# Earlier steps in the queues of an attention and mixture-of-experts kernel, and its first scores by matmuls of 512 columns

## The chip, the cores and the metric

One core of a Trainium2 chip runs the whole kernel in one launch. The metric is the device time of that launch in microseconds (us), as a median over several runs. TensorE (PE) multiplies, VectorE (DVE), ScalarE (ACT) and GpSimd (POOL) work on rows, SyncE (SP) issues most of the DMAs. Each engine has a queue of its own and takes it strictly in the order in which the code was written; between engines only semaphores count.

## The reference

A transformer layer with modulation, on 32 batches of 256 tokens of 128 features:

```python
h = _layernorm(x, axis=-1) * (1 + ca) + sa
x = x + ga * _L0_attn_ref(h, Wq, bq, Wk, bk, Wv, bv)
h = _layernorm(x, axis=-1) * (1 + cb) + sb
x = x + gb * _L0_ffn_ref(h, w_gate, W1, b1, W2, b2)

# attention: 16 heads of 8 features, window of 128
q = (x @ Wq.T + bq).reshape(b, H, s, D)
mask = (j >= i - W_SIZE) & (j < i + W_SIZE)
qk = jnp.einsum('bhid,bhjd->bhij', q, k)
scores = jnp.where(mask, qk, 0.0) * scale
out = jnp.einsum('bhij,bhjd->bhid', jax.nn.softmax(scores, axis=-1), v)

# ffn: 8 experts, the best 2 of each token
gate = jax.nn.softmax(flat_x @ w_gate.T, axis=-1)
h = jax.nn.gelu(jnp.einsum('td,edh->teh', flat_x, W1) + b1, approximate=False)
out = jnp.einsum('ted,te->td', jnp.einsum('teh,ehd->ted', h, W2) + b2, cw)
```

Masked pairs have a score of zero, not minus infinity, so the softmax has to know their number and the sum of their values.

## The kernel before

**Attention.** A chunk `T` is two batches; there are 16. A chunk has 8 slots (`s` = 0 to 7), and a slot handles one group of 4 heads. All engines walk through the same list of slots (`over_groups`), 128 of them and 15 more in which the pipeline runs dry; what is written in `slot(it, g)` for one engine is that engine's queue. In slot G, PE computes the first scores of group G: `scores(h)` for h = 0 to 3, each into one of two PSUM banks, `pS1a` and `pS1b`. For each h it is two matmuls of 256 columns, one for each block of 128 queries (L1399), and one of 256 columns that adds the mask (L1402). DVE takes the row maxima from the bank (`maxima`, L993) and so frees it. The maxima go with the minus sign into `nshift`, PE adds them to the queries (L1450, L1453), ACT copies the result to `q_shift` (L1238), and in the next slot `shifted_scores` (L1414) computes the scores again, transposed and shifted, for ACT's exponentials (L1233). POOL zeroes what lies outside the window (L702, L704), PE weighs the values (L1435) one slot later.

**What a chunk needs first.** Beside these groups the slots of chunk T prepare the next chunks. x of chunk T+3 is loaded in slot 4 (L422, `x_in`), its layer statistics are taken by DVE at the end of slot 5 (L822, `layer_stats`), POOL takes the power in slot 7 (L631), DVE forms `mean_off` in slot 0 of the next chunk (L832, `layer_offset`), ACT normalises, PE projects to queries and keys in slots 4 and 5, ACT writes them to `flat` (L1186) in slots 5 and 6. From there they go through DRAM: SP writes `flats` (L449), reads `compact` (L456, slots 7 and 0), ACT rounds to `high` (L1192, `round_high`, keys in slot 0, queries in slot 2), DVE takes the remainder `low` (L848, `remainder`, at the end of slots 1 and 3), SP writes `images` (L469, slots 2 and 4), reads the keys `k_diag` (L477, slot 4) and the queries `q_pack` (L484, slot 5). The values are read back to `v_slot` in pieces of 8 numbers (L443, `load_v`, slot 4).

**After attention** POOL scatters the rows of each batch to its experts' regions (L724), DVE makes a table of the expert steps, and 72 steps of 256 rows follow: SP loads the rows (L589, `xs`), PE does two layers (L1549, L1567), POOL scatters the results (L786, `y_token`). A step may write its scatter addresses `dest` (L1132) only when an earlier scatter has landed. SP also loads, ahead of tiles 4 to 71, what the last stage needs: `fin_x` (L596, 16 loads) and `fin_gb` (L601, in two halves, stored where `probs` lay).

## Time and profile before

| what | value |
|---|---|
| median of 3 runs | 1182.74 us (1179.04 to 1188.64) |
| profiled execution, device time | 1185.57 us |
| its span, first to last instruction | 1183.6 us |
| mean granted clock of TensorE | 0.937 |
| busy in the span: PE, DVE, ACT, POOL | 86%, 61%, 58%, 60% |

Attention takes the span up to about 803 us, the emptying of the pipeline and the table up to 840, the expert steps up to about 1140, the last stage the rest. The rows that the prediction uses come from the timeline (start, duration, engine, line, operation, output and input, count, and in brackets the idle time just before and what ended it), from the groups of instructions by line, and from the table of windows. SPq is SP's queue issuing a DMA; the duration there is that of issuing. PEclk is the clock granted to TensorE as a share of 2.4 GHz.

### The profile page before, as it was taken

The numbers are of one execution on the slowest core, as the hardware profiler recorded it, in microseconds if no ns is written. First come the engines' busy times: TensorE is split into PE (matmuls) and PEld (weight loads), VectorE is DVE, ScalarE is ACT, GpSimd is POOL, SyncE is SP. The second block draws the span as 40 slices with busy tenths as digits, with TensorE's granted clock in tenths as the row PEclk, the third lists the DMA queues.
The fourth block names the chain that finished last, engine by engine and source line by source line (L and its number), as shares of the span: only waits on it lengthen the run. The fifth ranks groups of instructions, "written<-read, shape, count | busy, mean of one in ns | idle before, by whom it ended". The sixth has DMA issues, their size and how long they took to land.

```text
span 1183.6 us, 26492 instructions
## 1 busy us (share of the span) xinstructions
PE 1016.0 (86%) x7939; PEld 789.9 (67%) x7939; DVE 719.8 (61%) x2383; ACT 688.6 (58%) x1715; POOL 716.0 (60%) x991
## 2 busy tenths in 40 slices
PE   4388798898989988989889899992489999999967
PEld 2366576676666766767667677771379988888942
DVE  3356576776676767757767677762645555555525
ACT  3167575676766766767767677772235555555510
POOL 9125376686766866767768677777335555555530
PEclk9589898999988989989999999996689999999989
DMA  3779765747567466475674675511532222222238
GB/s 88 163 166 243 159 126 138 142 129 146 122 152 145 121 120 148 135 152 110 158 149 126 121 151 151 90 37 36 183 99 66 68 71 65 69 69 65 62 127 322
DMA packets 334587, 147.72 MB, mean 125 GB/s; under 512 B 212650, under 2 KB 298228, under 8 KB 334484
## 3 DMA queue, kind: packets, MB, share of 16 engines
q1 hardware_dynamic: 323284, 124.24, 46.7%
q0 software_dynamic: 8704, 17.97, 4.5%
q10 hardware_dynamic: 2496, 4.23, 0.9%
q8 instruction: 53, 0.87, 0.3%
q14 instruction: 50, 0.41, 0.1%
HBM read 81.06 MB, written 65.26 MB: 124 GB/s over the span
## 4 chain that ended last, share of the span: by engine, by line
POOL 39%; issue 30%; DMA 12%; PE 8%; DVE 4%; SPq 3%; ACT 1%; DVEq 1%; POOLq 1%; ACTq 0%
POOL x_expert L724 10%; DMA y_token<-y_out,dest 7%; POOL probs L704 7%; POOL probs L702 5%; POOL o_tmp L734 2%; POOL rstd L638 2%; POOL h2f L769 2%; POOL h_rows L750 2%; POOL x_res L773 2%; POOL h2f L746 2%; PE pO L1567 2%; DMA fin_y<-y_token 2%; POOL h2f L764 2%; POOL y_token L786 1%; ACT y_out L1313 1%
## 5 line engine op out<-in xcount | busy, mean ns | idle before, releaser
L786 POOL DMA_INDIRECT y_token<-y_out,dest x144 | 155.1, 1077 | 146.3 <-issue 78.5
L993 DVE TENSOR_REDUCE row_max<-pS1a 128x2 f32<-128x512 f32 x256 | 174.7, 682 | 69.3 <-PE pS1a L1402 68.7
L702 POOL TENSOR_SCALAR_AFFINE_SELECT probs<-probs 128x512 f32<-128x512 f32 x128 | 92.7, 724 | 203.4 <-ACT probs L1233 202.2
L993 DVE TENSOR_REDUCE row_max<-pS1b 128x2 f32<-128x512 f32 x256 | 174.1, 680 | 47.7 <-PE pS1b L1402 46.8
L1399 PE MATMUL pS1a<-k_diag,q_pack 128*128 128x256 f32 x512 | 135.7, 348 | 62.5 <-DVE row_max L993 45.0
L1233 ACT ACTIVATE probs<-pS2a 128x512 f32<-128x512 f32 x256 | 153.4, 599 | 54.9 <-PE pS2a L1414 50.4
L1233 ACT ACTIVATE probs<-pS2b 128x512 f32<-128x512 f32 x256 | 155.0, 606 | 30.5 <-PE pS2b L1414 30.2
L1399 PEld LDWEIGHTS pS1a<-k_diag,q_pack 128*128 128x128 f32 x512 | 82.4, 200 | 115.6 <-DVE row_max L993 59.4
L724 POOL DMA_INDIRECT x_expert<-h_rows,row_i x128 | 131.7, 1029 | 35.5 <-issue 35.5
L1567 PEld LDWEIGHTS pO<-w_ring,hidT 128*128 128x128 f32 x1152 | 138.8, 195 | 19.0 <-issue 17.7
L1567 PE MATMUL pO<-w_ring,hidT 128*128 128x128 f32 x1152 | 146.5, 281 | 4.9 <-DVE y_sum L1149 4.9
L1435 PE MATMUL pO<-probs,v_slot 128*32 128x256 f32 x2048 | 145.8, 405 | 0.1
L1414 PE MATMUL pS2b<-q_shift,k_diag 128*128 128x256 f32 x512 | 127.4, 331 | 4.0 <-ACT probs L1233 1.2
L1399 PE MATMUL pS1b<-k_diag,q_pack 128*128 128x256 f32 x512 | 115.6, 308 | 16.5 <-DVE row_max L993 16.0
L1414 PE MATMUL pS2a<-q_shift,k_diag 128*128 128x256 f32 x512 | 122.5, 321 | 2.7 <-ACT probs L1233 2.7
L1313 ACT ACTIVATE y_out<-y_sum,row_gate 128x128 f32<-128x128 f32 x144 | 50.0, 394 | 126.8 <-DVE y_sum L1149 126.8
L1399 PEld LDWEIGHTS pS1b<-k_diag,q_pack 128*128 128x128 f32 x512 | 81.2, 196 | 39.0 <-DVE row_max L993 26.6
L1435 PEld LDWEIGHTS pO<-probs,v_slot 128*32 128x32 f32 x2048 | 55.4, 113 | 52.7 <-issue 20.5
L704 POOL TENSOR_SCALAR_AFFINE_SELECT probs<-probs 128x512 f32<-128x512 f32 x128 | 90.4, 706 | 0.0
L1238 ACT ACTIVATE q_shift<-pB 128x256 fp32r<-128x256 f32 x128 | 49.3, 385 | 69.5 <-PE pB L1453 69.2
L1414 PEld LDWEIGHTS pS2b<-q_shift,k_diag 128*128 128x128 f32 x512 | 81.8, 200 | 7.4 <-ACT probs L1233 6.0
L1116 DVE COPY w_ring<-experts 128x1156 f32 x72 | 55.5, 771 | 49.0 <-PE pO L1567 35.3
(219 smaller groups left out, 2169.4 us busy)
## 6 DMA issues: line engine op xcount, KB each, us to landing
images<-high SPq DMA_DIRECT2D x64, 256.0 KB, 2.3
k_diag<-images SPq DMA_DIRECT2D x64, 192.0 KB
q_pack<-images SPq DMA_DIRECT2D x64, 192.0 KB
xs<-x_expert SPq DMA_DIRECT2D x72, 130.0 KB, 2.4
flats<-flat SPq DMA_DIRECT2D x32, 256.0 KB, 6.2
compact<-flats SPq DMA_DIRECT2D x128, 64.0 KB, 2.8
images<-low SPq DMA_DIRECT2D x32, 256.0 KB, 2.1
fin_y<-y_token SPq DMA_DIRECT2D x16, 512.0 KB, 5.5
```

The lines of the kernel that those rows point to most:

```text
L702: pool.affine_select(out=pr[:, :, P:2 * P], in_=pr[:, :, P:2 * P], compare_op=ALU.is_ge, fill=0.0, base=0, pattern=[[0, HG], [-1, P]], cha ...
L704: pool.affine_select(out=pr[:, :, 2 * P:3 * P], in_=pr[:, :, 2 * P:3 * P], compare_op=ALU.is_ge, fill=0.0, base=-1, pattern=[[0, HG], [1, P]],
L724: pool.indirect_dma_start(x_expert[:, :], bass.IndirectOffsetOnAxis(ap=row_i[:, b, k, e:e + 1], axis=0), h2_rows[:, b, e, k, :], None).the ...
L786: pool.indirect_dma_start(y_token[:, :], bass.IndirectOffsetOnAxis(ap=dest[:, (u - 1) % SU, k:k + 1], axis=0), y_out[:, (u - 1) % 2, k, :] ...
L993: dve.tensor_reduce(row_max[:, g % 2, h, :], pS1[h % 2][:, :].rearrange("p (k j) -> p k j", k=NBLK), AX_X, ALU.max).then_inc(s_red, 1)
L1116: dve.tensor_copy(w_ring[:, r, :], experts[:, bass.ds(e, 1), :].rearrange("p o n -> p (o n)")).then_inc(s_w, 1)
L1233: act.activation(probs[:, g % 2, h, :], pS2[h % 2][:, :], ACT.Exp).then_inc(s_exp, 1)
L1313: act.activation(y_out[:, q, k, :], y_sum[:, q, k, :], ACT.Copy, scale=row_gate[:, (u - 1) % SU, k:k + 1]).then_inc(s_yout, 1)
L1399: pe.matmul(pS1[h % 2][:, k * S:(k + 1) * S], q_pack[:, par, s, k * P:(k + 1) * P], k_diag[:, par, h, s, :], start=(k == 0), stop=False, s ...
L1414: last = pe.matmul(pS2[h % 2][:, k * S:(k + 1) * S], k_diag[:, g2 // CG, h, g2 % CG, k * P:(k + 1) * P], q_shift[:, g % 2, :], start=True, ...
L1435: last = pe.matmul(pO[SLOT * h:SLOT * h + SLOT, 0:S], v_slot[:, g3 // CG, k, g3 % CG, h, :], probs[:, (g - 3) % 2, h, k * S:(k + 1) * S], ...
L1567: last = pe.matmul(pO[:, k * E:(k + 1) * E], hidT[:, q, c, k * P:(k + 1) * P], w, start=(c == 0), stop=(c == HC - 1))
```

## The change

Two kinds of edit stand together.

The first moves steps in the queues. In SP's, of chunk T+1, the second image, the keys and now the queries too are issued in slot 3, the values and x in slot 4; the store of `x_mid` moves from slots 1 and 5 to slots 2 and 6. In ACT's, the second rounding moves from slot 2 to slot 1 and the normalising back by up to two slots; in DVE's, the second remainder moves from the end of slot 3 to that of slot 2, and `layer_offset` from the start of slot 0 to its end. In the slots past the last group, POOL's scatters go four at a time to slots with `g % GB == 0`, and ACT copies the masked sums earlier. Behind attention the 16 loads of `fin_x` no longer stand together ahead of tile 4, but two behind each of tiles 4 to 11.

The second changes `scores`: a bank now holds one block of 128 queries against the 256 keys of two heads. The two matmuls of 256 columns become one of 512; the mask's matmul still has 256 columns, now written to two pieces of the bank and read from one block twice. `maxima` reads the bank as two heads.

```diff
@@ SP
-                if soon and s == 4:
+                if soon and s == 3:
                     write_image(T + 1, 1)
                     read_keys(T + 1, 1 - par)
+                    read_queries(T + 1, 1 - par)
+                if soon and s == 4:
                     load_v(T + 1, 1 - par)
-                if soon and s == 5:
-                    read_queries(T + 1, 1 - par)
+                if farther and s == 4:
+                    load_x_at(T + 3, 1 - par)
                 if ahead and s == 5:
                     store_v(T + 2)
-                if farther and s == 4:
-                    load_x_at(T + 3, 1 - par)
...
-            for t in range(CHUNKS):
-                sp.dma_start(fin_x[:, t, :, :], x_mid_wide[t]).then_inc(s_fx, 16)
             sp.wait_ge(s_pv, GROUPS)
             for half in range(2):
                 for u in range(SU):
                     tile_load(1 + half, u)
+                    for t in range(2 * (SU * half + u), 2 * (SU * half + u) + 2):
+                        sp.dma_start(fin_x[:, t, :, :], x_mid_wide[t]).then_inc(s_fx, 16)
@@ POOL
+                if G < GROUPS and g % GB in (1, 2) and live(GB * it + g // GB - 4, NB):
+                    scatter_rows(GB * it + g // GB - 4, g % GB - 1)
+                if G >= GROUPS and g % GB == 0 and live(GB * it + g // GB - 4, NB):
+                    for k in range(NBLK):
+                        scatter_rows(GB * it + g // GB - 4, k)
@@ DVE
-                def maxima(h):
-                    dve.wait_ge(s_s1, HG * G + h + 1)
-                    dve.tensor_reduce(row_max[:, g % 2, h, :], pS1[h % 2][:, :].rearrange("p (k j) -> p k j", k=NBLK),
+                def maxima(u):
+                    pair, k = u // NBLK, u % NBLK
+                    dve.wait_ge(s_s1, HG * G + u + 1)
+                    dve.tensor_reduce(row_max[:, g % 2, PAIR * pair:PAIR * pair + PAIR, k], pS1[u % 2][:, :].rearrange("p (h j) -> p h j", h=PAIR),
                                       AX_X, ALU.max).then_inc(s_red, 1)
...
-                if soon and s in (1, 3):
-                    remainder(T + 1, s // 2)
+                if ahead and s == (1 if first else 0):
+                    layer_offset(T + 2)
+                if soon and s in (1, 2):
+                    remainder(T + 1, s - 1)
@@ ACT
-                if soon and s in (0, 2):
-                    round_high(T + 1, s // 2)
+                if soon and s in (0, 1):
+                    round_high(T + 1, s)
@@ PE
-                    for k in range(NBLK):
-                        pe.matmul(pS1[h % 2][:, k * S:(k + 1) * S], q_pack[:, par, s, k * P:(k + 1) * P],
-                                  k_diag[:, par, h, s, :], start=(k == 0), stop=False, skip_group_check=True)
-
-                    pe.matmul(pS1[h % 2][:, P:P + NBLK * P], identb[:, :], neg[:, :, :].rearrange("p k j -> p (k j)"),
+                    pe.matmul(pS1[u % 2][:, :], q_pack[:, par, s, k * P:(k + 1) * P], k_diag[:, par, PAIR * pair:PAIR * pair + PAIR, s, :],
+                              start=True, stop=False, skip_group_check=True)
+
+                    pe.matmul(pS1[u % 2][:, :].rearrange("p (h j) -> p h j", h=PAIR)[:, :, (1 - k) * P:(2 - k) * P], identb[:, :],
+                              neg[:, k, :].unsqueeze(1).broadcast_to([P, PAIR, P]),
                               start=False, stop=True, skip_group_check=True).then_inc(s_s1, 1)
```

SP's queue from slot 1 to slot 5 of a chunk in the middle, before:

```order
L568 DMA x_mid<-x_res 128x2x128
L469 DMA images<-high 128x512 x2
L469 DMA images<-low 128x512
L555 DMA cs_all<-mod_rows 128x256
L469 DMA images<-high 128x512 x2
L469 DMA images<-low 128x512
L477 DMA k_diag<-images 24x4x512 x4
L443 DMA v_slot<-v_rows 128x32x8 x2
L422 DMA x_in<-in_L_attn_x_dram 128x4x128
L484 DMA q_pack<-images 24x4x512 x4
L432 DMA v_rows<-v_tok 128x4x128
```

and in the changed kernel, where lines are numbered a little higher:

```order
L470 DMA images<-high 128x512 x2
L470 DMA images<-low 128x512
L556 DMA x_mid<-x_res 128x2x128
L559 DMA cs_all<-mod_rows 128x256
L470 DMA images<-high 128x512 x2
L470 DMA images<-low 128x512
L478 DMA k_diag<-images 24x4x512 x4
L485 DMA q_pack<-images 24x4x512 x4
L444 DMA v_slot<-v_rows 128x32x8 x2
L423 DMA x_in<-in_L_attn_x_dram 128x4x128
L433 DMA v_rows<-v_tok 128x4x128
```

The four loads of `q_pack` now stand ahead of `v_slot` and `x_in`, and the store of `x_mid` behind the first image.

DVE's queue where slot 2 ends and slot 3 begins, before:

```order
L894 TENSOR_TENSOR chosen_b<-chosen 128x16
L993 TENSOR_REDUCE row_max<-pS1b 128x2
L1045 SCALAR_TENSOR_TENSOR nshift<-row_max,nfloor 128x4x2
L993 TENSOR_REDUCE row_max<-pS1a 128x2
L899 TENSOR_TENSOR place<-pO,next_row 128x16
```

and in the changed kernel:

```order
L899 TENSOR_TENSOR chosen_b<-chosen 128x16
L999 TENSOR_REDUCE row_max<-pS1b 128x2
L1049 SCALAR_TENSOR_TENSOR nshift<-row_max,nfloor 128x4x2
L853 TENSOR_TENSOR low<-compact,high 128x512
L999 TENSOR_REDUCE row_max<-pS1a 128x2
L904 TENSOR_TENSOR place<-pO,next_row 128x16
```

The remainder `low` of the queries now stands ahead of slot 3's maxima; before, it stood behind them.

DVE's queue at the start of slot 0, before:

```order
L993 TENSOR_REDUCE row_max<-pS1a 128x2
L918 CAST row_i<-row_f 128x4
L931 TENSOR_TENSOR h_rows<-top_exp,gate_inv 128x2x2
L832 SCALAR_TENSOR_TENSOR mean_off<-mean_var,rstd 128x4
L993 TENSOR_REDUCE row_max<-pS1b 128x2
L1019 TENSOR_SCALAR e_arg<-nshift 128x4x2x4
```

and in the changed kernel, up to the slot's end:

```order
L923 CAST row_i<-row_f 128x4
L936 TENSOR_TENSOR h_rows<-top_exp,gate_inv 128x2x2
L999 TENSOR_REDUCE row_max<-pS1b 128x2
L1023 TENSOR_SCALAR e_arg<-nshift 128x4x2x4
L999 TENSOR_REDUCE row_max<-pS1a 128x2
L1041 RECIPROCAL rden<-o_rows 128x32
L999 TENSOR_REDUCE row_max<-pS1b 128x2
L1049 SCALAR_TENSOR_TENSOR nshift<-row_max,nfloor 128x4x2
L837 SCALAR_TENSOR_TENSOR mean_off<-mean_var,rstd 128x4
```

`mean_off` has moved behind all of the slot's maxima.

## Rows read from the trace of the kernel before

**Rows 1.** A window: time, five engines' busy time, PEclk, DMA share, GB/s

```profile
320.00:480.00 160.00, 142.64 (x1206) 107.52 (x1205) 108.43 (x363) 105.81 (x257) 107.97 (x160) 0.93 0.63 139
```

**Rows 2.** Groups by line on DVE: busy, mean ns, idle time before

```profile
L822 DVE BATCH_NORM_STATS2 stats<-x_in 128x6 f32<-128x128 f32 x64 | 13.9, 279 | 53.1 <-DMA x_in<-in_L_attn_x_dram 53.1
L832 DVE SCALAR_TENSOR_TENSOR mean_off<-mean_var,rstd 128x4 f32<-128x4 f32 x16 | 5.7, 356 | 19.2 <-POOL rstd L631 19.2
```

**Rows 3.** Timeline of ACT, slots 6, 7, 0, 1 of chunk 7, then 13

```profile
419.53 0.38 ACT L1238 ACTIVATE q_shift<-pB 128x256 fp32r<-128x256 f32 x1 [0.65 <-PE pB L1453]
429.64 0.39 ACT L1238 ACTIVATE q_shift<-pB 128x256 fp32r<-128x256 f32 x1 [0.85 <-PE pB L1453]
434.54 0.39 ACT L1238 ACTIVATE q_shift<-pB 128x256 fp32r<-128x256 f32 x1 [0.45 <-PE pB L1453]
440.33 0.38 ACT L1238 ACTIVATE q_shift<-pB 128x256 fp32r<-128x256 f32 x1 [0.59 <-PE pB L1453]
...
703.65 0.38 ACT L1238 ACTIVATE q_shift<-pB 128x256 fp32r<-128x256 f32 x1 [0.65 <-PE pB L1453]
708.85 0.38 ACT L1238 ACTIVATE q_shift<-pB 128x256 fp32r<-128x256 f32 x1 [0.69 <-PE pB L1453]
```

**Rows 4.** Timeline of chunk 7, DVE and PE around the load of x

```profile
422.18 0.87 DVE L822 BATCH_NORM_STATS2 stats<-x_in 128x6 f32<-128x128 f32 x4 [3.50 <-DMA x_in<-in_L_attn_x_dram]
423.82 0.79 PE L1399 MATMUL pS1a<-k_diag,q_pack 128*128 128x256 f32 x2 [2.78 <-DVE row_max L993]
```

**Rows 5.** Windows, just behind that idle time

```profile
426.00:430.00 4.00, 4.00 (x29) 2.37 (x29) 2.03 (x8) 1.85 (x6) 2.63 (x5) 0.58 0.89 257
```

**Rows 6.** Timeline of SP's queue in slots 3 to 7 of chunk 7

```profile
407.64 0.32 SPq L469 DMA_DIRECT2D images<-low  x1
408.07 1.65 SPq L477 DMA_DIRECT2D k_diag<-images  x4
409.83 6.29 SPq L443 DMA_DIRECT2D v_slot<-v_rows  x2
416.17 3.36 SPq L422 DMA_DIRECT2D x_in<-in_L_attn_x_dram  x1
419.63 1.67 SPq L484 DMA_DIRECT2D q_pack<-images  x4
...
431.19 3.23 SPq L456 DMA_DIRECT2D compact<-flats  x5
```

**Rows 7.** Timeline of DVE, ends of slots 2 and 3 of chunk 7

```profile
401.68 0.17 DVE L1045 SCALAR_TENSOR_TENSOR nshift<-row_max,nfloor 128x8 fp32r<-128x8 f32 x1
...
404.07 0.16 DVE L865 SCALAR_TENSOR_TENSOR mean_off<-mean_var,rstd 128x2 f32<-128x2 f32 x1 [0.43 <-POOL rstd L638]
...
406.55 1.07 DVE L848 TENSOR_TENSOR low<-compact,high 128x512 fp32r<-128x512 f32 x1
```

**Rows 8.** Timeline of PE, slot 0 of chunk 8, after `mean_off`

```profile
437.43 0.50 PE L1399 MATMUL pS1b<-k_diag,q_pack 128*128 128x256 f32 x2 [1.23 <-DVE row_max L993]
```

**Rows 9.** Timeline, SP's queue of chunk 13, and ACT in chunk 14's slot 0

```profile
700.32 4.60 SPq L484 DMA_DIRECT2D q_pack<-images  x4
...
717.69 1.11 ACT L1192 CAST high<-compact 128x512 fp32r<-128x512 f32 x1 [1.62 <-DMA compact<-flats]
```

**Rows 10.** Timeline of PE, from one bank's first scores past the second scores

```profile
403.53 0.48 PE L1399 MATMUL pS1a<-k_diag,q_pack 128*128 128x256 f32 x2
...
404.21 0.45 PE L1508 MATMUL pB<-v_slot,tri 128*128 128x144 f32 x2
```

**Rows 11.** Groups by line and shape on PE, each matmul counted twice

```profile
L1549 PE MATMUL pS2a<-xsT,w_ring 128*128 128x256 f32 x144 | 37.7, 385 | 0.0
...
L1362 PE MATMUL pPa<-hT,w_dc 128*128 128x512 f32 x32 | 16.5, 598 | 2.1 <-ACT hT L1176 2.1
```

**Rows 12.** Timeline of the first expert steps, PE and DVE

```profile
861.08 0.69 PE L1535 MATMUL pB<-ident,xs 128*128 128x128 f32 x2 [3.79 <-DMA xs<-x_expert]
...
884.11 0.16 DVE L1132 TENSOR_TENSOR dest<-parts,xs 128x2 int32<-128x2 f32 x1 [4.33 <-DMA y_token<-y_out,dest]
```

More of the change, by code:

```diff
@@ L51 @@
 PARTS = 3
+PAIR = HG // NBLK
 QROWS = PARTS * D
@@ L689, in _, with scatter_rows @@
             clear_keys(1)
+            def scatter_rows(B, k):
+                b = B % 2
+                if k == 0:
+                    apart(pool, s_row, B + 1)
+                    apart(pool, s_gate, B + 1)
+                    apart(pool, s_dup, B + 1)
+                for e in range(TOPK):
+                    pool.indirect_dma_start(x_expert[:, :], bass.IndirectOffsetOnAxis(ap=row_i[:, b, k, e:e + 1], axis=0),
+                                            h2_rows[:, b, e, k, :], None).then_inc(s_sc, 16)
             def slot(it, g):
@@ L714, in slot @@
                     batch_power(GB * it + g // GB - 2)
-                if g % GB in (1, 2) and live(GB * it + g // GB - 4, NB):
-                    B, b = GB * it + g // GB - 4, (g // GB) % 2
-                    if g % GB == 1:
-                        apart(pool, s_row, B + 1)
-                        apart(pool, s_gate, B + 1)
-                        apart(pool, s_dup, B + 1)
-                    k = g % GB - 1
-                    for e in range(TOPK):
-                        pool.indirect_dma_start(x_expert[:, :], bass.IndirectOffsetOnAxis(ap=row_i[:, b, k, e:e + 1], axis=0),
-                                                h2_rows[:, b, e, k, :], None).then_inc(s_sc, 16)
                 if g % GB == 3 and live(GB * it + g // GB - 1, NB):
@@ L1011, in slot @@
                     batch_offset(B - 2)
-                if ahead and not first and s == 0:
-                    layer_offset(T + 2)
                 if live(G, GROUPS):
@@ L1051, in slot @@
                     layer_mean(2)
-                if first and s == 1:
-                    layer_offset(2)
-                if soon and s in (1, 3):
-                    remainder(T + 1, s // 2)
+                if ahead and s == (1 if first else 0):
+                    layer_offset(T + 2)
+                if soon and s in (1, 2):
+                    remainder(T + 1, s - 1)
                 if ahead and s == 4:
@@ L1253, in slot @@
                     exponentials(1)
+                if live(G - 4, GROUPS) and j == 3 and G >= GROUPS:
+                    copy_masses()
                 if j == 3 and live(B - 2, NB):
@@ L1270, in slot @@
                     modulate(T + 2)
-                if soon and s in (0, 2):
-                    round_high(T + 1, s // 2)
+                if soon and s in (0, 1):
+                    round_high(T + 1, s)
                 if ahead and s in (5, 6):
                     flatten(T + 2, s - 5)
-                if live(G - 4, GROUPS) and j == 3:
-                    act.wait_ge(s_mk, batch + 1)
-                    after(act, s_f1, NBLK * (batch - 1))
-                    act.copy(o_mask[:, b4, :, :, :].rearrange("p k h v -> p (k h v)"),
-                             pB[:, 0:NBLK * H * NV]).then_inc(s_mkcp, 1)
+                if live(G - 4, GROUPS) and j == 3 and G < GROUPS:
+                    copy_masses()
                 if live(G - 2, GROUPS):
                     exponentials(3)
-                if first and s == 2:
-                    normalise(2, 0, [0, 1])
-                if ahead and not first and s in (0, 1):
-                    normalise(T + 2, par, [s])
                 if ahead and s == 2:
+                    normalise(T + 2, par, [0, 1])
+                if ahead and s == 3:
                     normalise(T + 2, par, [2])
@@ L1389, in slot, with scores @@
                 farther = live(T + 3, CHUNKS)
-                def scores(h):
-                    if s == 0 and h == 0:
+                def scores(u):
+                    pair, k = u // NBLK, u % NBLK
+                    if s == 0 and u == 0:
                         pe.wait_ge(s_kd, 16 * HG * (T + 1))
```

14 lines of the change are left out of this document (9 added, 5 removed).

## The prediction

> **What bounds the kernel now.** I read the windows first. In the middle of attention PE is busy for 142.64 of 160 us and no other engine for more than 70% [rows 1], so a slot is close to PE's own work, and what is left to find is where PE stands still. The groups by line on DVE name it: `layer_stats` sat 53.1 us behind the load of `x_in`, thirteen waits (chunks 0 to 12; the first three chunks of x are loaded ahead of the loop or without a wait), and `mean_off` 19.2 us behind POOL's power, of which thirteen waits stand in the slots 0 [rows 2]. Then the slots themselves, by the start of `q_shift`, once in each: slot 6 of chunk 7 takes 429.64 - 419.53 = 10.11 us, slot 7 takes 4.90, slot 0 of chunk 8 takes 5.79; in chunk 13, which loads no x, slot 6 takes 5.20 [rows 3]. So a chunk loses 4.9 us in slot 6 and 0.9 in slot 0.
>
> The chain is this. At the end of slot 5 DVE waits 3.50 us for x; behind that wait in its queue stand the maxima that free PE's bank, and PE idles 2.78 us for them [rows 4]. The first 0.72 us of the wait cost nothing. After that idle time PE is granted 0.58 of its clock [rows 5], most of the time the lower of its two levels, 1.2 GHz; of the 4.91 us the other 2.13 are that. x comes late because SP issues it behind `v_slot`, whose issue alone takes 6.29 us (it is cut into pieces of 8 numbers), and all of it waits for the image `low` at 407.64 [rows 6], which DVE makes at the end of slot 3, from 406.55 to 407.62 [rows 7].
>
> **Slot 6, the main term.** All thirteen waits: 53.1 - 13 x 0.72 = 43.7 us of idle PE, and for the clock 13 times something between 0 and 2.13; I take 1.5, since a short idle time should leave the clock alone: 19.5. Together 63 us is what can be had. The remainder moves to the end of slot 2, where `nshift` is done at 401.85 [rows 7], so it ends at about 402.9 instead of 407.6: 4.7 us earlier. ACT's rounding moves a slot earlier and so stays ahead of it. In SP's queue the keys follow as before, but the queries now stand ahead of `v_slot`: 1.67 us of issue [rows 6], and some 0.4 us because they need the image that was issued just before. `v_slot` is therefore issued 4.7 - 1.67 - 0.4 = 2.6 us earlier, at 407.2 instead of 409.83. From its issue to the landing of x it is 422.18 - 409.83 = 12.35 us [rows 4, 6], and I leave that as it is. So each wait shrinks by 2.6 us: 53.1 - 13 x (2.6 + 0.72) = 9.9 us of idle time remain. I add 4 because DVE arrives some 0.3 us earlier in shorter slots, and 2 for one chunk with a wait far above the mean (4.1) that still loses clock. 16 remain, **47 are gained**. Bounds: 63, if x lands in time everywhere; and if the queries' transfer also pushes `v_slot` back (four loads of 192 KB at some 200 GB/s, 3.8 us in place of the 2.1 that I counted), the shift is 0.9 us: 53.1 - 13 x 1.62 = 32 remain with 5 for the clock, 26 gained.
>
> **Slot 0.** `layer_offset` between the first two maxima makes PE wait 1.23 us [rows 8]. At the end of the slot POOL's power has long been there. Behind it on DVE are only the next slot's maxima; ACT normalises two slots later, in slots 2 to 4, still ahead of PE's transposes in slot 4. I take 0.8 of the 0.89 us by which slot 0 is longer, 13 times: **10.4**. The other bound is nothing: in chunk 14, where slot 6 had no stall, ACT waited 1.62 us for `compact` in slot 0 instead [rows 9]. There, though, the queries' issue was held up for 4.60 us behind `v_slot` and the flats behind it; now the queries are gone by then, and `x_mid`'s store no longer holds the first image either. `compact` was issued at 431.19, early in slot 7 [rows 3, 6]; the flats can leave some 5 us sooner, as much as slot 6 loses.
>
> **What is displaced.** The remainder (1.07 us) now stands ahead of slot 3's maxima. DVE waits 0.43 us there for `mean_off` anyway and for PE before it [rows 7], so most is absorbed; ACT gets 1.1 us of rounding in slot 1 and loses a normalising. Bounds 0 and 8 us (14 times 0.6), I take **+1.5**.
>
> **The matmul of 512 columns.** From 403.53 to 404.21 PE starts five matmuls of 256 columns, 0.136 us each, weight loads included, as these run beside it [rows 10]. 256 columns at one a cycle of 2.4 GHz are 0.107, so a merged pair saves one overhead of at most 0.03 us, 512 times: 15 us at best, nothing at worst. What is freed is a weight load that was hidden. The mask's matmul keeps its 256 columns and the maxima their 512. I take 0.01 on the part of the time in which PE is the bound: **3**.
>
> Here a rule speaks for more. The Trainium skill, "TensorE: Matmul & The Clock Gate", section "Back-to-back issue gap", gives a stream of weight loads and matmuls 131 ns for each of 512 columns. By that the merged matmul would cost no more than one of the old. The trace leans the other way: between matmuls of 256 and of 512 columns, each counted as two passes, the mean grows from 385 to 598 ns [rows 11], that is with the columns.
>
> **Pipeline's end.** POOL's scatters are the same number, in other places; ahead of the last group's selects they delay it by as much as they no longer delay later. 0, within 3 us either way.
>
> **Expert steps.** PE waited 3.79 us for tile 4 behind the 16 loads of `fin_x`, then ran slowly, 2.1 us by the surcharge of slot 6. That goes. But the first half of `fin_gb` was hidden in that wait; the second half, later, kept the `y_token` scatter from landing and cost DVE 4.33 us [rows 12]. Now the first half meets running steps as well: +4.3. Two `fin_x` loads in each of eight steps get in the way of scatters too, 0 to 8 us, I take 1.6. Sum: **0**, between -6 and +6.
>
> **Sum.** -47 - 10.4 + 1.5 - 3 + 0 + 0 = -58.9. From the profiled execution's 1185.6 us that gives 1126.7. That execution was 2.8 us above the median of the runs shown, so I predict 1124.
>
> **Rivals.**
> - x still late: the queries ahead of it take back what the earlier remainder gives. For it: q_pack's transfer is as large as the keys'. Gain 26 + 5 in slots 0, less 2: about 1155. Chance 0.14.
> - A new wait in slot 0: `compact` takes the place of `mean_off`, as in chunk 14 [rows 9]. No gain in slot 0, and up to 0.8 us more lost there: about 1140. Chance 0.08.
> - All waits gone and the expert steps better by 6: 63 + 11 + 5 + 6: about 1098. Chance 0.09.
> - One pass as short for 512 columns as for 256: 512 times 0.1 us more: about 1072. It is what the skill's figure would bring. Chance 0.02.
> - Slower: the merged matmul's moving operand comes from two separate pieces, and if TensorE took its 512 columns at the rate of a pass of rows 11, (598 - 385)/256 = 0.83 ns a column, it would need 0.426 us instead of 2 x 0.136: +0.154, 512 times is +79, against a gain of 56 without the matmul: about 1206. It decides from 56/512 = 0.11 us a bank. Against it: the same type goes at 0.136 for 256 columns today. Chance 0.05.
> - The forecast itself, 1108 to 1142: chance 0.62.
>
> **Range and chances.** The range of 1098 to 1157 takes in the first three rivals and the bounds of the main term, and leaves out the last two and some of the tails. Within 1% of 1182.7 is about what a measurement of this kernel can't tell from no change: 1171 to 1195. Faster by more 0.90, within 0.05 (the bounds on the bad side together: 26 - 8 - 6 = 12), slower 0.05.
>
> **What the profile would show.** Right: DVE's idle time in front of the x statistics about 1 us a chunk, 53 down to 15 to 20 in all; slot 6 of a middle chunk below 6.5 us and PEclk 1.0 in the middle of attention; slot 0 near 5.0 with nothing waiting at `mean_off`; x issued right behind `v_slot`, the queries before it; attention over by about 745 us instead of 803; the merged matmul with a spacing near 0.23 us; PE waiting for the first half of `fin_gb` around the fifth expert step. Wrong: waits of 3 us still before the statistics (first rival), ACT waiting for `compact` (second), PE's busy time up by a tenth (slower). What would make it wrong without any of these: the shorter slots turning the 12.35 us between `v_slot` and x into more, because more transfers then fall together.

## The result, and the profile after

The changed kernel takes 1203.86 us (median of 4 runs, 1198.31 to 1205.19), the kernel before beside it 1183.99 (4 runs). The ratio is 1.016, 95% interval 1.0106 to 1.0213: slower by 20 us, where 1124 us were forecast. The interval excludes no change; whether the loss is above 2% it leaves open. The profiled execution has a span of 1202.6 us, 19.0 more than before.

I read the starts of `q_shift` first: there are 128, one in each slot, and the interval that begins with one is the slot. In the table `start` is the time up to the first of them; the slots are summed over all chunks, and behind them stand the end (last `q_shift` to the first transposes of the experts) and the experts with the last stage:

| us | start | s1 | s2 | s3 | s4 | s5 | s6 | s7 | s0 | end | experts |
|---|---|---|---|---|---|---|---|---|---|---|---|
| before | 50.6 | 81.0 | 83.5 | 80.9 | 90.9 | 95.3 | 145.8 | 78.0 | 87.5 | 49.6 | 340.4 |
| after, difference | +1.9 | 0.0 | +10.0 | -2.4 | -0.2 | +14.9 | +0.7 | +0.1 | -5.7 | +6.4 | -6.6 |

Slot 6, of which 47 us were to be gained, has not moved (its sum is uneven: kernels whose attention is the same have 145.8 and 136.5), and slots 2 and 5 have grown. The groups by line that answer to [rows 2], and three more, of the changed kernel (busy, mean ns, idle time before):

```profile
L827 DVE BATCH_NORM_STATS2 stats<-x_in 128x6 f32<-128x128 f32 x64 | 13.9, 278 | 51.0 <-DMA x_in<-in_L_attn_x_dram 51.0
L837 DVE SCALAR_TENSOR_TENSOR mean_off<-mean_var,rstd 128x4 f32<-128x4 f32 x16 | 2.4, 151 | 3.0 <-POOL rstd L631 3.0
L1049 DVE SCALAR_TENSOR_TENSOR nshift<-row_max,nfloor 128x8 fp32r<-128x8 f32 x128 | 45.2, 353 | 4.4
L749 POOL TENSOR_TENSOR h_rows<-h2f,cs_all 128x256 f32<-128x256 f32 x32 | 23.3, 727 | 38.3 <-DMA x_expert<-h_rows,row_i 36.8
L1458 PE MATMUL pB<-q_pack,ident_r 128*128 128x256 f32 x128 | 49.7, 388 | 29.8 <-DVE nshift L1049 27.8
```

and the last three of these groups before:

```profile
L1045 DVE SCALAR_TENSOR_TENSOR nshift<-row_max,nfloor 128x8 fp32r<-128x8 f32 x128 | 25.0, 195 | 4.4
L750 POOL TENSOR_TENSOR h_rows<-h2f,cs_all 128x256 f32<-128x256 f32 x32 | 23.4, 732 | 3.3 <-DMA x_expert<-h_rows,row_i 0.8
L1450 PE MATMUL pB<-q_pack,ident_r 128*128 128x256 f32 x128 | 49.5, 387 | 4.0 <-DVE nshift L1045 3.1
```

The wait for x is nearly as long as it was; the one at `mean_off` is down from 19.2 to 3.0 us. New are 20.2 us in `nshift`, an instruction of 0.17 us whose mean went from 195 to 353 ns, with 25 us of PE waiting for it, and 36 us in which POOL waits, ahead of `h_rows`, until the scatters to `x_expert` have landed.

**x is as late as before.** SP's queue in chunk 7, answering to [rows 6]:

```profile
410.46 0.32 SPq L470 DMA_DIRECT2D images<-low  x1
410.89 1.65 SPq L478 DMA_DIRECT2D k_diag<-images  x4
412.63 1.64 SPq L485 DMA_DIRECT2D q_pack<-images  x4
414.38 9.58 SPq L444 DMA_DIRECT2D v_slot<-v_rows  x2
424.00 3.35 SPq L423 DMA_DIRECT2D x_in<-in_L_attn_x_dram  x1
```

and DVE at the end of slot 5, answering to [rows 4]:

```profile
430.12 0.87 DVE L827 BATCH_NORM_STATS2 stats<-x_in 128x6 f32<-128x128 f32 x4 [2.95 <-DMA x_in<-in_L_attn_x_dram]
```

The `q_shift` that begins slot 1 stands at 392.42 us before and at 399.08 after. From there, `low` leaves after 11.4 us instead of 15.2, `v_slot` after 15.3 instead of 17.4. But issuing `v_slot` takes 9.58 us in place of 6.29, so x leaves after 24.9 instead of 23.8 and lands after 31.0 instead of 29.8. Two microseconds won in the queue are lost with three. Chunk 7 is on the high side: over the thirteen waits, the mean time from `v_slot`'s issue to the landing of x goes from 12.7 to 15.2 us.

**Slot 2: DVE and POOL stand in each other's way.** Timeline of DVE at the end of slot 2 of chunk 7:

```profile
408.35 1.09 DVE L1049 SCALAR_TENSOR_TENSOR nshift<-row_max,nfloor 128x8 fp32r<-128x8 f32 x1
409.35 1.08 DVE L853 TENSOR_TENSOR low<-compact,high 128x512 fp32r<-128x512 f32 x1
```

of POOL beside it:

```profile
408.17 0.65 POOL L712 TENSOR_SCALAR_AFFINE_SELECT probs<-probs 128x512 f32<-128x512 f32 x1
408.76 0.64 POOL L714 TENSOR_SCALAR_AFFINE_SELECT probs<-probs 128x512 f32<-128x512 f32 x1
409.37 1.09 POOL L636 TENSOR_SCALAR var_eps<-mean_var 128x2 f32<-128x2 f32 x1
```

`nshift` starts while the first select runs and ends when the second does, at 409.4; then `low` runs, and POOL's `var_eps`, 0.22 us elsewhere, ends with it. Before, `nshift` of that slot started at 401.68 [rows 7] and the first select at 401.81: DVE was ahead by 0.13 us. ACT and POOL in slot 2 before:

```profile
400.15 1.09 ACT L1192 CAST high<-compact 128x512 fp32r<-128x512 f32 x1
401.13 0.61 ACT L1233 ACTIVATE probs<-pS2b 128x512 f32<-128x512 f32 x1
401.81 0.63 POOL L702 TENSOR_SCALAR_AFFINE_SELECT probs<-probs 128x512 f32<-128x512 f32 x1 [0.98 <-ACT probs L1233]
```

and ACT in the changed kernel:

```profile
407.21 0.60 ACT L1237 ACTIVATE probs<-pS2b 128x512 f32<-128x512 f32 x1 [0.21 <-PE pS2b L1422]
```

So it is the rounding that turned the order round. Before, POOL waited 0.98 us for the last exponentials, which stood behind ACT's 1.09 us of `high`; with the rounding moved to slot 1 they are done sooner. Counted from the slot's `q_shift` (397.51 and 404.24), the select starts after 3.93 us instead of 4.30, while `nshift` starts after 4.11 instead of 4.17. What `nshift` loses is counted as busy, not as waiting, so only a mean that grew shows it. The maxima, read from PSUM, never grow so (0.62 to 0.70 us, beside POOL or not). The Trainium skill describes it ("SBUF — State Buffer", "SBUF: two separate sides"): a DVE instruction with two SBUF inputs and one of POOL's that reads SBUF share one pair of ports as an exclusive lock, and whichever starts first holds it for its whole instruction. The trace agrees: `nshift` takes 1.09 us here and 0.17 us where POOL is made to wait for it (below). It also shows that `nshift` did not get its turn between the two selects, but only behind both.

**Slot 5: a late scatter.** POOL in slots 3, 4 and 5, then DVE in slot 5:

```profile
412.84 0.96 POOL L698 DMA_INDIRECT x_expert<-h_rows,row_i  x1 [0.30 <-issue]
420.81 0.73 POOL L749 TENSOR_TENSOR h_rows<-h2f,cs_all 128x256 f32<-128x256 f32 x1 [2.99 <-DMA x_expert<-h_rows,row_i]
426.51 0.64 POOL L712 TENSOR_SCALAR_AFFINE_SELECT probs<-probs 128x512 f32<-128x512 f32 x1 [1.12 <-ACT probs L1237]
425.43 0.49 DVE L860 BATCH_NORM_STATS2 stats<-x_res 128x6 f32<-128x128 f32 x2 [1.79 <-POOL x_res L772]
426.54 0.63 DVE L1049 SCALAR_TENSOR_TENSOR nshift<-row_max,nfloor 128x8 fp32r<-128x8 f32 x1
```

The keys (410.89) and queries (412.63) are now issued ahead of or beside the last scatter (412.84); before, the last one left well ahead of the keys (408.07):

```profile
405.61 0.95 POOL L724 DMA_INDIRECT x_expert<-h_rows,row_i  x1 [0.30 <-issue]
```

In the changed kernel POOL waits for the landing until 420.81, 7 us after the end of the issue. POOL's chain `h_rows`, `x_res` slips, DVE waits 1.79 us for `x_res`, and `nshift` meets the select by 0.03 us. In the two chunks where POOL waited only 0.7 us, slot 5 has its old 6.08 us; in the others of the middle it has 7.0 to 7.7.

**The rest.** The window that answers to [rows 1]:

```profile
320.00:480.00 160.00, 142.18 (x1122) 93.98 (x1121) 107.55 (x339) 107.61 (x263) 109.05 (x165) 0.96 0.63 133
```

and two merged matmuls, each with the mask's behind it, answering to [rows 10]:

```profile
405.51 0.47 PE L1406 MATMUL pS1a<-k_diag,q_pack 128*128 128x512 f32 x1
405.83 0.28 PE L1409 MATMUL pS1a<-neg,identb 128*128 128x256 bf16 x1
406.32 0.49 PE L1406 MATMUL pS1b<-k_diag,q_pack 128*128 128x512 f32 x1
406.66 0.28 PE L1409 MATMUL pS1b<-neg,identb 128*128 128x256 bf16 x1
```

From the start of a merged matmul to that of the mask's it is 0.32 to 0.34 us. Before, the pair of 256 columns that starts at 403.53 [rows 10] took as much to the mask's:

```profile
403.86 0.28 PE L1402 MATMUL pS1a<-neg,identb 128*128 128x256 bf16 x1
```

DVE's waits for a landed `y_token` scatter, answering to [rows 12], are shorter one by one:

```profile
890.70 0.16 DVE L1136 TENSOR_TENSOR dest<-parts,xs 128x2 int32<-128x2 f32 x1 [2.89 <-DMA y_token<-y_out,dest]
907.83 0.16 DVE L1136 TENSOR_TENSOR dest<-parts,xs 128x2 int32<-128x2 f32 x1 [2.78 <-DMA y_token<-y_out,dest]
```

But there are four of 1.9 to 2.9 us between 890 and 917 us, where before one of 4.33 stood out, and all 62 together are 66.2 us as against 66.6.

### The profile page after: what moved, and what is told of

Read it like the earlier page. It is cut to its first block, busy times and chain, and to the rows that moved or that the text cites. A ratio compares the mean times of both kernels' runs of the same rounds, so it can differ in the third digit from the quotient of the medians.

```text
span 1202.6 us, 25455 instructions
## 1 busy us (share of the span) xinstructions
PE 1017.1 (85%) x7427; PEld 728.3 (61%) x7427; DVE 727.1 (60%) x2383; ACT 687.2 (57%) x1715; POOL 707.0 (59%) x991
## 4 chain that ended last, share of the span: by engine, by line
POOL 37%; issue 29%; DMA 21%; PE 5%; DVE 3%; SPq 3%; POOLq 1%; ACT 0%; DVEq 0%; ACTq 0%
POOL x_expert L698 9%; DMA x_expert<-h_rows,row_i 8%; DMA y_token<-y_out,dest 8%; POOL probs L712 6%; POOL probs L714 5%; POOL y_token L791 3%; POOL rstd L638 2%; POOL h_rows L749 2%; POOL h2f L768 2%; POOL x_res L772 2%; DMA fin_y<-y_token 2%; POOL h2f L763 1%; POOL var_eps L636 1%; POOL o_tmp L733 1%; POOL h2f L745 1%
## 5 line engine op out<-in xcount | busy, mean ns | idle before, releaser
L791 POOL DMA_INDIRECT y_token<-y_out,dest x144 | 149.0, 1035 | 145.4 <-DVE row_gate L1137 75.9
L712 POOL TENSOR_SCALAR_AFFINE_SELECT probs<-probs 128x512 f32<-128x512 f32 x128 | 89.8, 701 | 188.0 <-ACT probs L1237 187.7
L1406 PE MATMUL pS1a<-k_diag,q_pack 128*128 128x512 f32 x256 | 134.4, 525 | 62.2 <-DVE row_max L999 44.7
L1575 PE MATMUL pO<-w_ring,hidT 128*128 128x128 f32 x1152 | 142.6, 277 | 7.2 <-DVE y_sum L1153 7.2
L1406 PEld LDWEIGHTS pS1a<-k_diag,q_pack 128*128 128x128 f32 x256 | 50.4, 197 | 111.8 <-DVE row_max L999 58.4
L1406 PE MATMUL pS1b<-k_diag,q_pack 128*128 128x512 f32 x256 | 114.6, 448 | 0.8 <-DVE row_max L999 0.5
L1248 ACT ACTIVATE q_shift<-pB 128x256 fp32r<-128x256 f32 x128 | 49.4, 386 | 87.5 <-PE pB L1461 87.3
L1422 PEld LDWEIGHTS pS2a<-q_shift,k_diag 128*128 128x128 f32 x512 | 82.2, 202 | 3.9 <-ACT probs L1237 3.4
L714 POOL TENSOR_SCALAR_AFFINE_SELECT probs<-probs 128x512 f32<-128x512 f32 x128 | 80.8, 631 | 0.0
```

The costliest lines, as they stand in the source:

```text
L712: pool.affine_select(out=pr[:, :, P:2 * P], in_=pr[:, :, P:2 * P], compare_op=ALU.is_ge, fill=0.0, base=0, pattern=[[0, HG], [-1, P]], cha ...
L714: pool.affine_select(out=pr[:, :, 2 * P:3 * P], in_=pr[:, :, 2 * P:3 * P], compare_op=ALU.is_ge, fill=0.0, base=-1, pattern=[[0, HG], [1, P]],
L791: pool.indirect_dma_start(y_token[:, :], bass.IndirectOffsetOnAxis(ap=dest[:, (u - 1) % SU, k:k + 1], axis=0), y_out[:, (u - 1) % 2, k, :] ...
L1406: pe.matmul(pS1[u % 2][:, :], q_pack[:, par, s, k * P:(k + 1) * P], k_diag[:, par, PAIR * pair:PAIR * pair + PAIR, s, :], start=True, stop ...
L1422: last = pe.matmul(pS2[h % 2][:, k * S:(k + 1) * S], k_diag[:, g2 // CG, h, g2 % CG, k * P:(k + 1) * P], q_shift[:, g % 2, :], start=True, ...
L1575: last = pe.matmul(pO[:, k * E:(k + 1) * E], hidT[:, q, c, k * P:(k + 1) * P], w, start=(c == 0), stop=(c == HC - 1))
```

## The experiments

Differences by slot below are sums over all chunks against the kernel before, as in the table. "A" is the theory that the moved steps cost the time, through DMAs and through DVE beside POOL.

**The two kinds of edit apart.** The wide scores alone in the kernel before:

```diff
-                    for k in range(NBLK):
-                        pe.matmul(pS1[h % 2][:, k * S:(k + 1) * S], q_pack[:, par, s, k * P:(k + 1) * P],
-                                  k_diag[:, par, h, s, :], start=(k == 0), stop=False, skip_group_check=True)
...
+                    pe.matmul(pS1[u % 2][:, :], q_pack[:, par, s, k * P:(k + 1) * P], k_diag[:, par, PAIR * pair:PAIR * pair + PAIR, s, :],
...
```

> The kernel before with the 512-column scores alone, no step moved. Theory A (the loss comes from the moved steps, through the DMAs and through DVE's instructions that stand beside POOL's): nshift stays at 25 us in all 128 (0.17 us each in most slots), slots within 0.1 us of before, the kernel within 5 us of 1184. Theory B (the wide matmul or the new layout of the maxima costs the time): 12 to 20 us slower, nshift near 45 us in all, PE waiting some 28 us for nshift.

1183.68 us against 1185.8, ratio 0.9996 (0.997 to 1.0022). `nshift` 25.6 us in all, slots 4 and 5 5.80 and 6.08 us. The wide matmul costs and gives nothing that the runs can tell: by the interval at most 4 us less or 3 more. The moved steps alone:

> The changed kernel with the scores by two matmuls of 256 columns again: only the moved steps remain. Theory A: as slow as the changed kernel, 1200 to 1206 us, with POOL waiting some 37 us for the x_expert scatters ahead of h_rows and nshift near 45 us in all. Theory B: at least 12 us faster than the changed kernel, below 1190, nshift near 25 us.

1197.04 us, ratio 1.0122 (1.0083 to 1.0162), 3 us below the range that I gave; POOL's wait 36.4 us, `nshift` 46.4. Slots 2 and 5 differ by +9.8 and +12.9, slot 6 by -4.9, which is within what its sum varies by. The loss is in the moved steps.

**The queries ahead of the values, taken back and put in.** The changed kernel with

```diff
                 if soon and s == 3:
                     write_image(T + 1, 1)
                     read_keys(T + 1, 1 - par)
-                    read_queries(T + 1, 1 - par)
...
+                if soon and s == 5:
+                    read_queries(T + 1, 1 - par)
                 if ahead and s == 5:
                     store_v(T + 2)
```

> The changed kernel with one line moved back: the four loads of q_pack stand in slot 5 again, behind the values and x; the second image and the keys stay in slot 3. Theory A (the queries ahead of the values are what takes the gain back: they delay v_slot's issue and so x, and the landing of the x_expert scatters for which POOL waits): v_slot's issue back near 6.3 from 9.2 us, DVE's wait for x under 15 us in all, POOL's wait ahead of h_rows under 5 us, slot 5 back to 6.1 or 6.5; 1140 to 1155 us. Rival (the keys and the values, one slot earlier than before, collide with the scatters by themselves): POOL's wait stays above 25 us and slot 5 above 6.8, 1165 us or more.

1143.37 us, ratio 0.9694 (0.9617 to 0.9772): this one line is worth 4.6% (1.016 to 0.9694) and turns the change into a gain. SP's queue in chunk 7 of this run:

```profile
425.29 1.65 SPq L478 DMA_DIRECT2D k_diag<-images  x4
427.05 6.62 SPq L444 DMA_DIRECT2D v_slot<-v_rows  x2
433.71 2.98 SPq L423 DMA_DIRECT2D x_in<-in_L_attn_x_dram  x1
436.79 1.67 SPq L485 DMA_DIRECT2D q_pack<-images  x4
```

and its groups:

```profile
L828 DVE BATCH_NORM_STATS2 stats<-x_in 128x6 f32<-128x128 f32 x64 | 13.9, 278 | 12.5 <-DMA x_in<-in_L_attn_x_dram 12.5
L750 POOL TENSOR_TENSOR h_rows<-h2f,cs_all 128x256 f32<-128x256 f32 x32 | 23.5, 733 | 26.7 <-DMA x_expert<-h_rows,row_i 25.2
```

Slot 6 is -50.1, slot 5 +1.7. Half of the expectation on POOL fell: its wait stays at 25 us, about 2 us a chunk, so the keys and the image ahead of them, now beside the scatters, make most of it; but 2 us are hidden, 3 are not. By chunk, slot 5 stays at 6.08 us with waits of up to 2.3 us here, and in the changed kernel it is 7.0 with a wait of 2.9 and 7.65 with one of 3.6. The other way round, one line in the kernel before:

```diff
                     read_keys(T + 1, 1 - par)
+                    read_queries(T + 1, 1 - par)
                     load_v(T + 1, 1 - par)
-                if soon and s == 5:
-                    read_queries(T + 1, 1 - par)
```

> The kernel before with one line moved: the four loads of q_pack stand ahead of the values, and x behind them, in slot 4. Theory A: x leaves later by the queries' own issue (1.7 us) and because v_slot's issue grows from 6.0 to about 9 us, together some 4.7 us, so DVE's wait for x grows from 4.1 to 8 or 9 us a chunk, slot 6 to 14 to 15.5 us, and with the thirteen chunks the time to 1183 + 60, between 1230 and 1255 us; the x_expert scatters landed before the keys were read here, so POOL's wait stays under 5 us. Rival (the queries cost only their own 1.7 us of issue, as the prediction had it, with 0.4 more): 1183 + 27 = 1210 us, slot 6 near 12.2.

1246.45 us, ratio 1.0563 (1.0515 to 1.0611). Chunk 7 of this run, SP's queue:

```profile
439.35 1.57 SPq L484 DMA_DIRECT2D q_pack<-images  x4
441.03 9.13 SPq L443 DMA_DIRECT2D v_slot<-v_rows  x2
450.21 3.52 SPq L422 DMA_DIRECT2D x_in<-in_L_attn_x_dram  x1
```

and its group on x:

```profile
L821 DVE BATCH_NORM_STATS2 stats<-x_in 128x6 f32<-128x128 f32 x64 | 13.9, 279 | 110.6 <-DMA x_in<-in_L_attn_x_dram 110.6
```

Slot 6 is +58.6, no other slot differs by more than 0.6. So the queries ahead cost their 1.6 us of issue and 3 us more in `v_slot`'s. The time lies in the range of A, far from the rival's 1210. POOL's wait is 0.7 us: here the scatters were out before the keys.

**The early remainder by itself.** The kernel before with ACT's second rounding in slot 1 and `remainder` moved:

```diff
-                if soon and s in (1, 3):
-                    remainder(T + 1, s // 2)
+                if soon and s in (1, 2):
+                    remainder(T + 1, s - 1)
```

> The kernel before with ACT's second rounding in slot 1 and DVE's second remainder at the end of slot 2, and nothing else; SP's order is the old one, the queries behind x. Theory A (the prediction's main step was right in itself, and only the queries ahead of the values spoil it): SP issues the second image as soon as it is made, so v_slot and x leave 3 to 4 us earlier, v_slot's issue stays near 6 us, the wait for x falls from 53 to below 15 us and slot 6 to 5.2 to 6.5; slots 1 to 3 together grow by 0.7 us (nshift 1.08 in slot 2, then behind POOL's selects): -50 x 0.95 + 9 = about 1145 us, between 1138 and 1152. Rival (x is late for another reason): above 1170.

1144.49 us, ratio 0.966 (0.9618 to 0.9702); the wait for x is 10.7 us, slot 6 -52.3, slots 1 to 3 +9.1 together (+3.2, +7.2, -1.3). This is the prediction's main step, and its mechanism holds: a middle slot 6 is 5.20 us, as in chunk 13 before. POOL's wait is 27.5 us and `nshift` 40.1 us in all, with 1.01 to 1.05 us in most of the slots 2 though `mean_off` and the normalising are where they were: the early rounding and remainder alone bring both.

**`mean_off` and ACT's normalising by themselves**, in the kernel before:

```diff
-                if ahead and not first and s == 0:
-                    layer_offset(T + 2)
...
+                if ahead and s == (1 if first else 0):
+                    layer_offset(T + 2)
...
-                if ahead and not first and s in (0, 1):
-                    normalise(T + 2, par, [s])
                 if ahead and s == 2:
+                    normalise(T + 2, par, [0, 1])
+                if ahead and s == 3:
                     normalise(T + 2, par, [2])
```

> The kernel before with the layer's mean_off at the end of slot 0 and ACT's normalising in slots 2 and 3. Theory A (in slot 0 nshift takes the place of mean_off: it starts earlier and so meets POOL's multiplications): the wait for POOL's power falls from 19 to about 3 us but nshift in slot 0 is 0.5 to 0.6 us long, slot 0 from 5.79 to about 5.66, the kernel within 5 us of before. Rival (the 0.8 us that the prediction took, given back only because other moves stood beside it): slot 0 at 5.0, 8 to 12 us faster.

1184.28 us, ratio 1.0013 (0.9992 to 1.0034). The wait is gone and nothing is gained:

```profile
L832 DVE SCALAR_TENSOR_TENSOR mean_off<-mean_var,rstd 128x4 f32<-128x4 f32 x16 | 2.4, 152 | 2.9 <-POOL rstd L631 2.9
L1043 DVE SCALAR_TENSOR_TENSOR nshift<-row_max,nfloor 128x8 fp32r<-128x8 f32 x128 | 29.1, 228 | 4.4
```

In slot 0 `nshift` is 0.55 us long, beside POOL's multiplications, and slot 0 is 5.65 instead of 5.79 in the middle. Slots 1 to 3 together are +4.9: two normalisings, 0.89 us, now stand ahead of ACT's `q_shift` at the end of slot 2.

**POOL made to wait for DVE.** The changed kernel with x loaded in slot 2 (below), and

```diff
                     apart(pool, s_exp, HG * (G - 1))
+                    if live(G, GROUPS):
+                        apart(pool, s_nm, G + 1)
```

> The changed kernel with x loaded in slot 2 (1155 us), and POOL's first select of a slot waits until DVE has done that slot's nshift; nothing else. Theory A (nshift is long only because it starts while one of POOL's instructions runs): nshift 0.17 us in slots 2 and 5, some 31 us in all instead of 47 (slot 0 stays at 0.55, it meets POOL's multiplications), slot 2 from 5.84 to about 5.0, slot 5 shorter by 0.5; 1135 to 1142 us. Rival (nshift waits for something else, such as its own operands or the queue): nshift unchanged and the added wait costs up to 10 us.

1159.62 us, not the 1135 to 1142 that I expected, where 1155.51 stood without the wait. The mechanism showed and the gain did not: `nshift` is 0.17 us in slots 2 and 5, 26.4 us in all, and slot 2 is 4.94, but slot 3 went from 4.89 to 5.97. POOL in slot 3 of this run, in a middle chunk:

```profile
386.84 1.30 POOL L714 TENSOR_SCALAR_AFFINE_SELECT probs<-probs 128x512 f32<-128x512 f32 x1 [0.51 <-DVE nshift L1051]
388.10 0.63 POOL L716 TENSOR_SCALAR_AFFINE_SELECT probs<-probs 128x512 f32<-128x512 f32 x1
389.01 0.73 POOL L638 TENSOR_TENSOR rstd<-var_eps,minus_half 128x2 f32<-128x2 f32 x1
```

and DVE:

```profile
386.61 1.09 DVE L855 TENSOR_TENSOR low<-compact,high 128x512 fp32r<-128x512 f32 x1
389.77 0.16 DVE L872 SCALAR_TENSOR_TENSOR mean_off<-mean_var,rstd 128x2 f32<-128x2 f32 x1 [1.19 <-POOL rstd L638]
```

`low` now holds the select, the batch's power is late, and DVE waits for it ahead of the maxima. At the end of slot 2 the remainder costs about the same whichever goes first. The added wait has a price of its own: slot 7 is 5.30 us instead of 4.89, and POOL's wait for the scatters grows from 38.8 to 49.2 us. So slot 5 stays at 7.18 us, where 0.5 less was expected, and the run doesn't tell what the select alone costs there.

**x ahead of everything.** In the kernel before:

```diff
+                if farther and s == 2:
+                    load_x_at(T + 3, 1 - par)
                 if soon and s == 2:
                     write_image(T + 1, 0)
...
-                if farther and s == 4:
-                    load_x_at(T + 3, 1 - par)
```

> The kernel before with one line moved: x of chunk T+3 is loaded ahead of the first image, in slot 2, not behind the values in slot 4. Theory A (x is late only because it stands behind v_slot in SP's queue): DVE's wait for x goes from 53 us to under 5, slot 6 from 10.1 to about 5.3 us, 1120 to 1128 us in all. Rival (the 256 KB only move the crowding: another transfer, the values or compact, comes late in place of x): slot 6 keeps 2 us or more of its stall or slots 0 and 2 grow, 1150 us or more.

1140.4 us, ratio 0.9646 (0.959 to 0.9701). The wait for x is 0.0, slot 6 -64.1, but the time is 12 us above the range that I gave: slot 0 is +8.9 and slot 7 +6.1 (all of it in chunk 1), and ACT waits 48.9 us for `compact` in all instead of 24.9 in the kernel with the wide scores alone. The same in the changed kernel:

> The changed kernel with x of chunk T+3 loaded in slot 2, ahead of the first image. Theory A: the wait for x goes (some 50 us in the changed kernel), but POOL's wait for the scatters and the long nshift stay, so slots 2 and 5 keep their 0.9 and 1 to 1.5 us: 1140 to 1155 us, 15 to 30 us slower than the kernel before with the same load moved. Rival (the scatters land late because of x's transfer): POOL's wait of 37 us goes as well, 1125 us or less.

1155.51 us, ratio 0.9769 (0.972 to 0.9819), at the upper end of the range: slot 6 -64.1, but slot 5 +17.1 and POOL's wait 38.8, so the late scatter has nothing to do with x.

**Combinations.** Two that put the queries back in that last kernel, the second with the waiting selects too:

> The changed kernel with x loaded in slot 2 and the queries in slot 5. Theory A: POOL's wait for the scatters goes (39 us to under 5) and with it slot 5 falls from 7.2 to 6.1 or 6.5: 1155 - 13 x 0.9 = about 1143 us, between 1138 and 1148. Rival of the keys and values: no difference to 1155.

> x in slot 2, the queries in slot 5, and the selects behind nshift, on the changed kernel. Theory A: the two gains add, slot 2 near 5.0 and slot 5 at 6.1: 1155 - 12 - 13 = 1125 to 1132 us, which would be faster than the kernel before with x in slot 2 alone (1140). Rival (they share one cause and don't add): 1136 to 1143.

1140.88 us (0.965, 0.9579 to 0.9721), slot 5 +2.2, in the range, though POOL's wait is 26.8 us and not under 5; and 1144.61 us (0.9683, 0.9608 to 0.9758), slots 2 and 3 4.94 and 5.98, above the range of A and that of the rival: the waiting selects give nothing here either. Then x early in the kernel before with `x_mid`'s store moved and `mean_off` at the end of slot 0, and the changed kernel with x in slot 2, the queries in slot 5 and the second image's steps where they were:

> The kernel before with x loaded in slot 2 (1140 us), the store of x_mid in slots 2 and 6 as in the changed kernel, and mean_off at the end of slot 0. Theory A: with x in slot 2 alone slot 0 grew from 5.79 to 6.5 us because compact came late behind x_mid's store in SP's queue; the store moved, slot 0 goes to 5.66 and all other slots stay: 1140 - 13 x 0.85 = about 1129 us, between 1124 and 1133. Rival (compact is late because the DMAs as such are later against shorter slots): 1136 or more, with ACT's wait for compact still above 40 us.

> The changed kernel with x in slot 2, the queries in slot 5 and the second rounding, remainder, image and keys back where they were before: all slots of the kernel before in the one that carries the wide scores, the moved store, mean_off, the scatters and the loads of fin_x. Theory A: as the run above within 4 us, 1124 to 1131 us, as the wide scores are worth nothing and the end (last q_shift to last instruction) is 387 to 390 us in either order. Rival (POOL's scatters at the end of their slots matter): slot 3 or 5 longer by 0.3 us or more than in the run above, 1133 or more.

1137.71 us (0.9618, 0.9586 to 0.965) and 1140.19 us (0.9652, 0.9619 to 0.9685). Both miss what A expected. The rival held for the first: ACT waits 47.3 us for `compact` all the same, so the store was not what kept it. What does is open. For the second it did not: slots 3 and 5 are no longer than in the first (4.88 and 6.08 us), and the two intervals overlap.

**The end.** In the seven kernels without the changed end it is 49.3 to 49.6 us from the last `q_shift` to the experts and 335.8 to 341.1 from there (mean 339.0); in the eight with it 55.3 to 56.0 and 331.1 to 336.1 (mean 332.8). The loads of `fin_x` alone in the kernel before, and in the kernel of 1137.71 us:

```diff
-            for t in range(CHUNKS):
-                sp.dma_start(fin_x[:, t, :, :], x_mid_wide[t]).then_inc(s_fx, 16)
...
                     tile_load(1 + half, u)
+                    for t in range(2 * (SU * half + u), 2 * (SU * half + u) + 2):
+                        sp.dma_start(fin_x[:, t, :, :], x_mid_wide[t]).then_inc(s_fx, 16)
```

> The kernel before with the loads of fin_x two behind each of tiles 4 to 11 and nothing else. Theory A (the end of the changed kernel holds a gain and a loss that cancel, and this is the gain): from the last q_shift to the first expert transposes 49.3 us as before, from there to the end 332 us instead of 339: 1176 us, ratio 0.994. Rival (as predicted, the two edits of the end are worth nothing each): 339 us, ratio 1.000.

> The kernel before with x loaded in slot 2, x_mid's store moved, mean_off at the end of slot 0 (1137.7 us) and the loads of fin_x two at a time, without the scatters of the changed kernel's end. Theory A: the expert steps' 6.5 us come off: 1131 us, 1128 to 1135, the fastest of all. Rival of e13: 1138.

1176.2 us, ratio 0.9973 (0.9931 to 1.0015), so by the times alone undecided; its profile has 49.5 and 332.9 us. With it the other comes to 1132.4 us, ratio 0.9598 (0.9562 to 0.9635), the lowest median of all, 5.5% below the changed kernel by the two ratios (49.5 and 335.4 us in its profile). Against the same kernel without the loads (0.9618) the intervals overlap. So only the profiles speak for the loads: the experts' part is 332.9 and 335.4 us with them, against the mean of 339.0 without, some 4 to 6 us. That the other part of the end (scatters four at a time, the copy of the masked sums earlier) costs the 6 us ahead of the experts follows by difference; it was not run alone.

## Why the prediction was wrong

- **Slot 6, -47.** This is the step that failed: "From its issue to the landing of x it is 422.18 - 409.83 = 12.35 us [rows 4, 6], and I leave that as it is." In the changed kernel it is 430.12 - 414.38 = 15.74, since `v_slot`'s issue grows from 6.3 to 9.6 us behind the queries (from 6.6 to 9.2 on the mean from chunk 1's on). `v_slot` does leave 2.1 us earlier (2.6 forecast), yet slot 6 sums to +0.7. The lower bound (26 gained) charged 3.8 us for the queries, where 1.6 of issue and about 3 behind them were due. Without the queries ahead the early remainder does take the stall away, -50.1 and -52.3 (by the prediction's own sum a shift of 4.7 us would have given all of the 63), and the 63 us as what can be had were right: -64.1 with x ahead of everything. x late behind the queries was my first rival, with a size far too small: it still gained 26 us where there was nothing.
- **Slot 5, no term at all, +14.9.** Neither the scatters to `x_expert` nor POOL's wait for their landing stood in the sum. I moved the keys and queries past POOL's queue without asking what they meet there.
- **Slot 0, -10.4.** Measured -5.7, of which 4.2 are the first two occurrences and one late one, and a middle slot only 0.13; alone it is -1.6 with +4.9 in slots 1 to 3. The new wait was not `compact` (rival two), for which ACT waits 21.9 us in all instead of 27.4, but `nshift` beside POOL's multiplications. ACT's normalising I costed at nothing.
- **What is displaced, +1.5, at most 8.** Slots 1 to 3 give +7.6, at the edge, but not as the prediction had it. The remainder was absorbed: slot 3, where it was to be paid for, sums to -2.4, and `mean_off` no longer waits there. The loss is +10.0 in slot 2, of which the early rounding and remainder by themselves bring +7.2. The prediction saw that ACT's rounding moves a slot earlier and gave POOL's selects no term; they now come 0.37 us sooner, ahead of `nshift`. The rounding was not run without the remainder, so this step rests on the order of the rows.
- **The matmul, -3, 0 to 15.** Nothing (0.9996), inside the bounds. By the slower rival the kernel with the wide scores alone would have been 79 us slower, by the short pass 51 us faster; neither holds here. The Trainium skill's figure of 131 ns for 512 columns ("TensorE: Matmul & The Clock Gate", "Back-to-back issue gap") is not what this matmul shows: it is 0.32 to 0.34 us from its start to the next one's.
- **Pipeline's end 0 within 3, expert steps 0 within 6.** +6.4 and -6.6: the sum was right by luck, and both parts were not. The 3.79 us of tile 4 are gone, as forecast. The cost that was to cancel it did not come: DVE's waits for `y_token` sum to 66.2 us as against 66.6, four of 1.9 to 2.9 us in place of one of 4.33.

The differences sum to +19.1, the span's 19.0. 24.9 are slots 2 and 5, beside a slot 6 that did not move. 3.6 of slot 5's 14.9 are chunk 14 alone (8.72 us instead of 5.14).

## What to carry to other kernels

Before a load is put ahead of another in a queue, ask how much longer the one behind will take to issue: here four loads of 192 KB lengthened the issue of a load in small pieces from 6 to 9 us, and everything behind it. The load that sets the path goes to the front, if its buffer is free: one line of this kind was worth 3.5%. And read the start of every DVE instruction with SBUF operands against POOL's: where they are 0.1 us apart today, as `nshift` and the select of slot 2 were, a shift of any queue can turn 0.17 us into 1.09, in busy time that no view of waits shows.
